# Three PSUM banks for dt, two softplus steps on GpSimd, and 64-row spreads in a selective scan

## The chip, the cores and the metric

The program runs on 8 NeuronCores of one Trainium2 chip, each with its own inputs and without exchange between them: two cores share a batch element, and each computes the whole Mamba block for it and then half of the rows of the attention block. The time is the device time in microseconds (us) of the slowest core. Engines are named as in the profile: PE (TensorE), DVE (VectorE), ACT (ScalarE), POOL (GpSimd), SP (SyncE, whose queue issues all DMAs here).

## The reference

A layer norm, a Mamba block with an MLP behind it, then an attention block. What matters here is the selective scan and what feeds it, for 1024 tokens, 512 channels and 32 states per channel:

```python
dt = jax.nn.softplus(dt_raw @ dt_proj_w.T + dt_proj_b)     # 512 channels
x, Bm = jnp.repeat(...), jnp.repeat(...)                   # 128 -> 512 channels
A = -jnp.exp(A_log)                                        # 512 x 32
def step(h, inp):
    x_t, dt_t, B_t, C_t = inp
    dA = jnp.exp(dt_t[..., None] * A)
    h = dA * h + (dt_t * x_t)[..., None] * B_t[:, :, None, :]
    y = jnp.einsum('bgpn,bgn->bgp', h, C_t)
    return (h, y)
```

## The kernel before

`stage12` holds the projection and the scan. The tokens are cut into two halves of TT = 512. A tile w is 128 rows, four channels by 32 states, times one half of the tokens; 128 tiles make a half (HALF_TILES), 32 tiles (TILES) one block `it` of 128 channels. A loop on each engine goes over w = 0 to 255, and everything else of the stage is hung on tile numbers: with t the half and i = w mod 128.

For tile w the engines do this. PE spreads dt and dt*x of the tile's four channels over 128 rows by a matmul with a 0/1 matrix (`spread_dt`, L885, into `dt_ps[:, w % 2]`; `spread_dtx`, L899, into one of two banks of `dtx_ps`). The values come as head and tail parts, 64 channels in 128 rows, in `dt_in` and `dtx_in`. ACT turns dt into the decay by Exp in place (L580). DVE multiplies dtx by B into a ring of five (`spread_b`, L700) and scans (`scan`, L717) into h, a ring of eight. POOL multiplies h by C (L430), and PE sums four tiles' products over the states (`sum_group`, L907, "the gather") into `y_ps`. In the second half each fourth tile (w % 4 == 3, "pooled") has its dtx copied by ACT (L589) and multiplied by POOL (L401) in place of DVE.

The orders. PE in iteration w: dt of w, dtx of w+1 (for a pooled tile four iterations ahead), then for w % 4 == 1 a gather, then a product (three matmuls, L36 to L38) or a transposition if one is set for the tile. DVE in iteration w: dtxB of w, scan of w-1, then small work. dt of w waits until the scan of w-2 is done, since it writes that scan's bank; dtx waits for the reader of its bank two uses before. POOL waits, at each w % 4 == 0, for the gather of two groups before.

The small work of the first half is the projection of both halves' tokens (products of `OUTS`, in two banks `o_ps`), brought out by ACT, and the softplus of 128 channels at a time, eight blocks, one ahead of the loop and seven in it at tiles given by `SOFT_*` behind the tile of its product: ACT Exp (+2), DVE adds one (+3), ACT Ln (+4, L491, which needs another table than Exp), DVE a guard and the error of 1+e (+5, `soft_error`, L683 and L684), ACT Exp of minus the log (+6, L495), the product with the error on DVE (+7, L224), three steps on POOL (+8 to +10, L226 to L231), rounded heads by ACT (+14, L502) and tails by DVE (+15, L688, L689). SP stores the four parts in eight DMAs and loads them for a block `it` spread over rows. The small work of the second half is the output projection, gate and norm of the first half's tokens and, from tile 64 of it, the MLP's first sets (`SETS_AT`).

PSUM has eight banks, all in use: `uy_ps` two (transpositions, and y), `o_ps` two, `dt_ps` two, `dtx_ps` two.

## Time and profile before

| | us |
|---|---|
| time, median of 3 runs | 1067.68 (1066.74 to 1090.06) |
| the profiled execution's own time | 1071.33 |
| its span on the slowest core (7) | 1069.6 |
| spans of the eight cores | 1052.8 to 1069.6 |
| granted clock of PE, the eight cores | 0.841 to 0.854 |
| busy on core 7: PE, DVE | 806.4, 768.6 |
| busy on core 7: POOL, ACT | 603.2, 462.6 |
| first scan, last scan starts | 68.1, 626.2 |

The profile is one execution on the slowest core. Busy time is a share of the whole span, though the scan is only a little over half of it, so tables by stretch say more than the totals. A busy PE is not PE at its peak: the ends of matmuls are modelled, and a matmul's record overlaps the next.

### The profile page before, as it was taken

How to read it: one execution, taken by the hardware profiler on the slowest of the kernel's cores; microseconds unless marked ns; L12 is line 12 of the kernel's file. 1: busy time of each engine (PE TensorE's matmuls, PEld its weight loads, DVE VectorE, ACT ScalarE, POOL GpSimd, SP SyncE). 2: the span in 40 equal slices, each digit the busy share in tenths (PEclk: the TensorE clock that was granted, in tenths of full speed). 3: DMA queues.
4: the chain of work that ended last, by engine and by line, in shares of the span. 5: the costliest groups of instructions: out<-in, count | busy, mean ns of one | idle time of the engine just before them, and what ended most of it. 6: DMA issues, size and time to landing. Idle time of an engine off the chain costs nothing. (4 is left out here: it accounts for less than half of the span.)

```text
span 1069.6 us, 10408 instructions; the slowest of 8 cores (1052.8 to 1069.6 us)
## 1 busy us (share of the span) xinstructions
PE 806.4 (75%) x3420; PEld 484.2 (45%) x3420; DVE 768.6 (72%) x937; ACT 462.6 (43%) x742; POOL 603.2 (56%) x413
## 2 busy tenths in 40 slices
PE   1548757778866776877888847979789994399698
PEld 1424334334422223433444425867668783255355
DVE  5259999999999979988889846174655513466854
ACT  4334754554643453466565634233234210134252
POOL 3027567667767767788898945232322754044553
PEclk9868987868956656968899977999999997679699
DMA  6351633254172361410510028332331336917001
GB/s 169 118 109 49 159 83 82 82 111 111 53 148 80 63 163 39 99 50 24 144 40 30 1 70 291 93 89 89 118 112 46 131 135 179 217 37 189 21 1 40
DMA packets 75269, 103.34 MB, mean 97 GB/s; under 512 B 7376, under 2 KB 34256, under 8 KB 75216
## 3 DMA queue, kind: packets, MB, share of 16 engines
q1 hardware_dynamic: 75216, 102.68, 36.3%
q8 instruction: 27, 0.44, 0.2%
q14 instruction: 26, 0.21, 0.1%
HBM read 72.18 MB, written 28.31 MB: 94 GB/s over the span
## 5 line engine op out<-in xcount | busy, mean ns | idle before, releaser
L430 POOL TENSOR_TENSOR s_hc<-s_h,s_C_in 128x512 f32<-128x512 f32 x256 | 336.3, 1331 | 169.2 <-DVE s_h L717 88.8
L580 ACT ACTIVATE s_dt_ps<-s_dt_ps,s_negA 128x512 f32<-128x512 f32 x256 | 168.4, 662 | 267.6 <-PE s_dt_ps L885 267.2
L885 PE MATMUL s_dt_ps<-s_dt_in,s_spread 128*128 128x512 f32 x256 | 141.6, 557 | 115.0 <-DVE s_h L717 113.7
L717 DVE TENSOR_TENSOR_SCAN s_h<-s_dt_ps,s_carry,s_dtxB 128x512 f32<-128x512 f32 x128 | 161.8, 1271 | 28.0 <-issue 27.9
L700 DVE TENSOR_TENSOR s_dtxB<-s_dtx_ps,s_B_in 128x512 f32<-128x512 f32 x224 | 149.8, 669 | 29.6 <-PE s_dtx_ps L899 29.0
L885 PEld LDWEIGHTS s_dt_ps<-s_dt_in,s_spread 128*128 128x128 f32 x256 | 57.0, 223 | 220.9 <-DVE s_h L717 198.4
L717 DVE TENSOR_TENSOR_SCAN s_h<-s_dt_ps,s_dtxB 128x512 f32<-128x512 f32 x128 | 154.6, 1208 | 0.2 <-DVE s_dtxB L700 0.2
L899 PE MATMUL s_dtx_ps<-s_dtx_in,s_spread 128*128 128x512 f32 x256 | 119.3, 487 | 36.6 <-DMA s_B_in<-B_s 24.1
L1283 POOL TENSOR_TENSOR s_w_tail<-s_raw,s_w_head 128x1536 fp32r<-128x1536 f32 (+1 forms) x20 | 58.9, 2952 | 126.6 <-ACT s_w_head L1172 108.4
L907 PE MATMUL s_uy_ps<-s_hc,s_gather 128*32 128x512 f32 x512 | 92.1, 800 | 3.3 <-POOL s_hc L430 3.3
L1930 POOL TENSOR_TENSOR s_row_sum<-s_row_sum,s_prob 128x1536 f32<-128x1536 f32 (+1 forms) x12 | 46.4, 3870 | 79.1 <-PE s_y_ps L2101 66.8
L899 PEld LDWEIGHTS s_dtx_ps<-s_dtx_in,s_spread 128*128 128x128 f32 x256 | 59.6, 233 | 53.3 <-issue 24.5
L1985 DVE TENSOR_REDUCE s_mx<-s_s_ps 128x1 f32<-128x512 f32 (+1 forms) x80 | 45.5, 595 | 30.9 <-PE s_s_ps L2065 25.0
L36 PE MATMUL s_o_ps<-x_head,in_w_head 128*128 128x512 f32 x136 | 61.8, 454 | 4.8 <-DVE s_dt_w_tail L792 3.8
L37 PE MATMUL s_o_ps<-x_tail,in_w_head 128*128 128x512 f32 x136 | 56.9, 418 | 0.0
L401 POOL TENSOR_TENSOR s_dtxB<-s_x_repeated,s_B_in 128x512 f32<-128x512 f32 x32 | 41.5, 1296 | 27.3 <-PE s_uy_ps L907 19.3
L36 PE MATMUL s_gu_ps<-x_head,s_w_head 128*128 128x512 f32 x112 | 46.7, 417 | 13.2 <-ACT s_gate_up_squares L1249 9.0
L2085 PE MATMUL s_e_ps<-s_q_stack,s_k_stack 98*128 98x512 f32 (+3 forms) x128 | 46.6, 427 | 12.8 <-DMA s_q_stack<-s_nm_t 12.8
L38 PE MATMUL s_o_ps<-x_head,in_w_tail 128*128 128x512 f32 x136 | 55.7, 410 | 0.0
L2062 PE MATMUL s_s_ps<-s_k_stack,s_q_stack 96*128 96x512 f32 (+1 forms) x80 | 40.0, 534 | 16.6 <-DMA s_k_stack<-k_s 13.6
L36 PE MATMUL s_acc_ps<-s_w_head,in_w_head 128*128 128x512 f32 x88 | 36.6, 416 | 14.5 <-POOL s_w_tail L1283 13.8
L36 PEld LDWEIGHTS s_o_ps<-x_head,in_w_head 128*128 128x128 f32 x136 | 27.9, 205 | 41.7 <-issue 30.8
(328 smaller groups left out, 1590.6 us busy)
## 6 DMA issues: line engine op xcount, KB each, us to landing
s_C_in<-C_s SPq DMA_DIRECT2D x32, 256.0 KB, 7.1
s_k_stack<-k_s SPq DMA_DIRECT2D x9, 512.0 KB, 14.8
dt_s<-s_parts SPq DMA_DIRECT2D x32, 128.0 KB, 2.4
dtx_s<-s_parts SPq DMA_DIRECT2D x32, 128.0 KB, 2.5
s_dt_in<-dt_s SPq DMA_DIRECT2D x8, 512.0 KB, 6.1
...
```

Source lines behind the costliest of these rows:

```text
L36: nc.tensor.matmul(out, w_head, x_head, start=first, stop=False)
L37: nc.tensor.matmul(out, w_head, x_tail, start=False, stop=False)
L38: return nc.tensor.matmul(out, w_tail, x_head, start=False, stop=last)
L430: nc.gpsimd.tensor_tensor(hc[:, w % 8], h[:, w % 8], C_in[:, it % 2, v % 4], ALU.mult).then_inc(multiplied, 1)
L580: nc.scalar.activation(decay(w), dt_ps[:, w % 2], ACT.Exp, scale=negA[:, i:i + 1]).then_inc(exp_done, 1)
L700: nc.vector.tensor_tensor(dtxB[:, w % BRING], dtx_ps[:, POSITION[w] % 2], B_in[:, it % 2], ALU.mult).then_inc(b_done, 1)
L717: nc.vector.tensor_tensor_scan(h[:, w % 8], decay(w), dtxB[:, w % BRING], start, ALU.mult, ALU.add).then_inc(scanned, 1)
L885: nc.tensor.matmul(dt_ps[:, w % 2], spread[:, sel], dt_in[:, u, half, :], start=True, stop=True).then_inc(dt_ready, 1)
L899: nc.tensor.matmul(dtx_ps[:, n % 2], spread[:, sel], dtx_in[:, u, half, :], start=True, stop=True).then_inc(dtx_ready, 1)
L907: last = nc.tensor.matmul(y_ps[STATE * r:STATE * (r + 1), :], gather[:, q], hc[:, (GROUP * g + r) % 8], start=q == 0, stop=q == TILES // G ...
L1283: nc.gpsimd.tensor_tensor(tail, source, head.bitcast(F32), ALU.subtract).then_inc(w_ready, 1)
L2085: nc.tensor.matmul(e_ps[:, hh, cols], k_st[0:QK + 2, it, hh, P * blk:P * (blk + 1)], q_st[0:QK + 2, it, hh, first_query(blk):OWN], start=T ...
```

## The change

Five edits, all in `stage12`.

1. **Banks.** `dt_ps` gets a third bank, so dt of w waits for the scan of w-3. The transpositions move out of `uy_ps` into `o_ps`; those of the way back (`BACK_AT`) use two banks instead of three, and the last two are one tile later.
2. **Order on PE.** dt of w+1 is issued in iteration w, behind dtx of w+1.
3. **Softplus.** The error is split in two: ACT makes (1+e)-1 by a Copy behind Ln, and POOL subtracts (+5). The product with the error moves to POOL too (+7). DVE keeps the guard.
4. **Spreads.** dt sits in rows 0 to 63 and dtx in rows 64 to 127 of one tile `both_in`, 32 channels' heads and tails each, so each spread is a matmul over 64 rows. Four stores of 128 rows replace eight of 64, and four loads of 32 rows replace two of 128; the 0/1 matrix is half as wide.
5. ACT brings outputs ahead of the transposed rows' copy in the same tile.

```diff
-    SOFT_EXP, SOFT_ONE, SOFT_LN, SOFT_ERROR, SOFT_INV, SOFT_SPLIT, SOFT_HEADS, SOFT_TAILS = 2, 3, 4, 5, 6, 7, 14, 15
+    SOFT_EXP, SOFT_ONE, SOFT_LN, SOFT_GUARD, SOFT_ERROR, SOFT_INV, SOFT_SPLIT, SOFT_HEADS, SOFT_TAILS = 2, 3, 4, 5, 5, 6, 7, 14, 15
-    BACK_AT = (57, 58, 59, 61)
+    BACK_AT = (57, 58, 60, 62)
-        dt_in = sb("dt_in", [P, 2, 2, TT], F32R)
-        dtx_in = sb("dtx_in", [P, 2, 2, TT], F32R)
+        both_in = sb("both_in", [P, 2, REP, TT], F32R)
-        uy_ps = ps("uy_ps", [P, 2, TT])
-        y_ps = uy_ps[:, 1, :]
+        y_ps = ps("y_ps", [P, TT])[:, :]
-        dt_ps = ps("dt_ps", [P, 2, TT])
+        dt_ps = ps("dt_ps", [P, 3, TT])
-        back_bank = lambda c: o_ps[:, c % 3, :] if c % 3 < 2 else uy_ps[:, 0, :]
-        u_bank = lambda t, s: uy_ps[:, 0 if t else s % 2, :]
+        back_bank = lambda c: o_ps[:, c % 2, :]
+        u_bank = lambda s: o_ps[:, s % 2, :]
...
             if step == 0:
-                ops.tensor_tensor(inv_w, inv_w, one_e, ALU.mult).then_inc(soft, 1)
+                ops.tensor_tensor(one_e, one_e, mag, ALU.mult).then_inc(soft, 1)
...
+        def soft_error(ops, eng, t, m):
+            eng.wait_ge(soft, SOFT_STEPS * (NC * t + m) + 5)
+            ops.tensor_tensor(mag, inv_w, mag, ALU.subtract).then_inc(soft, 1)
...
-                    for n, name in enumerate(("dt_s", "dtx_s")):
-                        for part in range(2):
-                            for half in range(2):
-                                sp.dma_start(d[name][m, half, 64 * part:64 * part + 64, tok],
-                                             parts[64 * half:64 * half + 64, 2 * n + part, :]).then_inc(parts_stored, 16)
+                    for n in range(4):
+                        sp.dma_start(d["both_s"][m, n, :, tok], parts[:, n, :]).then_inc(parts_stored, 16)
...
-                    sp.dma_start(dt_in[:, u].bitcast(F32), d["dt_s"][k, :, :, tok].rearrange("h r t -> r h t")).then_inc(loaded[u], 16)
-                    sp.dma_start(dtx_in[:, u].bitcast(F32), d["dtx_s"][k, :, :, tok].rearrange("h r t -> r h t")).then_inc(loaded[u], 16)
+                    for n in range(4):
+                        rows = slice(STATE * n, STATE * (n + 1))
+                        sp.dma_start(both_in[rows, u].bitcast(F32),
+                                     d["both_s"][k, n, :, tok].rearrange("(a r) t -> r a t", r=STATE)).then_inc(loaded[u], 16)
...
                     nc.scalar.activation(log_w, one_e, ACT.Ln).then_inc(soft, 1)
+                    nc.scalar.activation(inv_w, one_e, ACT.Copy, bias=-1.0).then_inc(soft, 1)
...
-                    nc.scalar.activation(inv_w, log_w, ACT.Exp, scale=-1.0).then_inc(soft, 1)
+                    nc.scalar.activation(one_e, log_w, ACT.Exp, scale=-1.0).then_inc(soft, 1)
...
                     nc.vector.scalar_tensor_tensor(log_w, one_e, 1.0, log_w, ALU.is_gt, ALU.mult).then_inc(soft, 1)
-                    nc.vector.scalar_tensor_tensor(one_e, one_e, 1.0, mag, ALU.subtract, ALU.subtract).then_inc(soft, 1)
...
-                    if w >= 2:
-                        pe.wait_ge(scanned, w - 1)
-                    nc.tensor.matmul(dt_ps[:, w % 2], spread[:, sel], dt_in[:, u, half, :], start=True, stop=True).then_inc(dt_ready, 1)
+                    if w >= 3:
+                        pe.wait_ge(scanned, w - 2)
+                    nc.tensor.matmul(decay(w), spread[0:64, q], both_in[0:64, u, r, :], start=True, stop=True).then_inc(dt_ready, 1)
...
-                    nc.tensor.matmul(dtx_ps[:, n % 2], spread[:, sel], dtx_in[:, u, half, :], start=True, stop=True).then_inc(dtx_ready, 1)
+                    nc.tensor.matmul(dtx_ps[:, n % 2], spread[64:P, q], both_in[64:P, u, r, :], start=True, stop=True).then_inc(dtx_ready, 1)
...
                 spread_dtx(0)
+                spread_dt(0)
                 for w in range(UP * HALF_TILES):
                     t, i = divmod(w, HALF_TILES)
-                    spread_dt(w)
                     for v in SPREADS[w]:
                         spread_dtx(v)
+                    if w + 1 < UP * HALF_TILES:
+                        spread_dt(w + 1)
```

PE around tile 202 of the second half, before: the first row is dt of tile 201, the last dt of tile 203 and the two dtx behind it (`s1_` is the stage's prefix).

```order
L885 MATMUL s1_dt_ps<-s1_dt_in,s1_spread 128x512
L899 MATMUL s1_dtx_ps<-s1_dtx_in,s1_spread 128x512
L907 MATMUL s1_uy_ps<-s1_hc,s1_gather 32x512 x4
L36 MATMUL s1_o_ps<-x_head,in_w_head 128x512
L37 MATMUL s1_o_ps<-x_tail,in_w_head 128x512
L38 MATMUL s1_o_ps<-x_head,in_w_tail 128x512
L885 MATMUL s1_dt_ps<-s1_dt_in,s1_spread 128x512
L36 MATMUL s1_o_ps<-x_head,in_w_head 128x512
L37 MATMUL s1_o_ps<-x_tail,in_w_head 128x512
L38 MATMUL s1_o_ps<-x_head,in_w_tail 128x512
L885 MATMUL s1_dt_ps<-s1_dt_in,s1_spread 128x512
L899 MATMUL s1_dtx_ps<-s1_dtx_in,s1_spread 128x512 x2
```

The same place in the changed kernel: the first row is dtx of tile 202, the second dt of tile 202, and the last dt of tile 204.

```order
L903 MATMUL s1_dtx_ps<-s1_both_in,s1_spread 128x512
L889 MATMUL s1_dt_ps<-s1_both_in,s1_spread 128x512
L911 MATMUL s1_y_ps<-s1_hc,s1_gather 32x512 x4
L36 MATMUL s1_o_ps<-x_head,in_w_head 128x512
L37 MATMUL s1_o_ps<-x_tail,in_w_head 128x512
L38 MATMUL s1_o_ps<-x_head,in_w_tail 128x512
L889 MATMUL s1_dt_ps<-s1_both_in,s1_spread 128x512
L36 MATMUL s1_o_ps<-x_head,in_w_head 128x512
L37 MATMUL s1_o_ps<-x_tail,in_w_head 128x512
L38 MATMUL s1_o_ps<-x_head,in_w_tail 128x512
L903 MATMUL s1_dtx_ps<-s1_both_in,s1_spread 128x512 x2
L889 MATMUL s1_dt_ps<-s1_both_in,s1_spread 128x512
```

dt of 202 stood behind the gather and a product; now it stands ahead of them.

DVE in the first softplus block of the loop, before: from the scan of tile +4 to the product with the error (L224), with the semaphores that each row waits for.

```order
L717 SCALAR_TENSOR_TENSOR s1_h<-s1_dt_ps,s1_dtxB 128x512 [waits s1_exp_done,s1_b_done]
L683 SCALAR_TENSOR_TENSOR s1_softplus<-s1_softplus 128x512 [waits s1_soft]
L684 SCALAR_TENSOR_TENSOR s1_softplus<-s1_softplus 128x512
L700 TENSOR_TENSOR s1_dtxB<-s1_dtx_ps,s1_B_in 128x512 [waits s1_scanned,s1_dtx_ready]
L717 SCALAR_TENSOR_TENSOR s1_h<-s1_dt_ps,s1_dtxB 128x512 [waits s1_exp_done,s1_b_done]
L700 TENSOR_TENSOR s1_dtxB<-s1_dtx_ps,s1_B_in 128x512 [waits s1_scanned,s1_dtx_ready]
L717 SCALAR_TENSOR_TENSOR s1_h<-s1_dt_ps,s1_dtxB 128x512 [waits s1_exp_done,s1_b_done]
L224 TENSOR_TENSOR s1_softplus<-s1_softplus 128x512 [waits s1_soft]
```

L684 and L224 are gone from DVE. POOL in the same block of the changed kernel, where L432 is the product of h and C, L234 the error, L222 the product with it, and the three behind are the steps that POOL had:

```order
L432 TENSOR_TENSOR s_hc<-s_h,s_C_in 128x512 x7
L234 TENSOR_TENSOR s_softplus<-s_softplus 128x512
L432 TENSOR_TENSOR s_hc<-s_h,s_C_in 128x512 x2
L222 TENSOR_TENSOR s_softplus<-s_softplus 128x512
L432 TENSOR_TENSOR s_hc<-s_h,s_C_in 128x512
L224 TENSOR_TENSOR s_softplus<-s_softplus 128x512
L432 TENSOR_TENSOR s_hc<-s_h,s_C_in 128x512
L226 TENSOR_TENSOR s_softplus<-s_softplus 128x512
L432 TENSOR_TENSOR s_hc<-s_h,s_C_in 128x512
L229 TENSOR_TENSOR s_softplus<-s_softplus,s_x_repeated 128x512
```

Five instructions of softplus stand between POOL's products in six tiles where three stood.

## Rows read from the trace of the kernel before

**Rows 1.** Stretches of the scan, core 7: busy us of each engine (instructions), clock, DMA.
```profile
68.00:353.00 285.00, 212.47 (x748) 107.66 (x747) 275.25 (x326) 149.31 (x250) 191.95 (x148) 0.80 0.39 92
353.00:500.00 147.00, 110.09 (x348) 48.34 (x347) 132.29 (x147) 73.17 (x119) 112.01 (x87) 0.72 0.32 79
500.00:628.00 128.00, 106.48 (x427) 55.19 (x426) 112.99 (x124) 81.15 (x119) 116.26 (x92) 0.96 0.17 46
```

**Rows 2.** Waits of DVE, 68 to 353 us: who, for whom, total us, times, longest.
```profile
DVE s_dtxB L700 <- PE s_dtx_ps L899: 8.8, 9, 1.9
```

**Rows 3.** Waits of DVE, 353 to 628 us.
```profile
DVE s_h L717 <- issue: 27.9, 18, 5.0
```

**Rows 4.** Timeline at 562 us: start, duration, engine, line, instruction, [idle before <- releaser].
```profile
562.02 1.27 DVE L717 TENSOR_TENSOR_SCAN s_h<-s_dt_ps,s_carry,s_dtxB 128x512 f32<-128x512 f32 x1
...
562.58 1.94 PE L907 MATMUL s_uy_ps<-s_hc,s_gather 128*32 128x512 f32 x8
...
563.79 0.68 DVE L700 TENSOR_TENSOR s_dtxB<-s_dtx_ps,s_B_in 128x512 f32<-128x512 f32 x1
564.39 1.27 DVE L717 TENSOR_TENSOR_SCAN s_h<-s_dt_ps,s_carry,s_dtxB 128x512 f32<-128x512 f32 x1
...
565.58 0.39 PE L885 MATMUL s_dt_ps<-s_dt_in,s_spread 128*128 128x512 f32 x1
...
566.01 0.66 ACT L580 ACTIVATE s_dt_ps<-s_dt_ps,s_negA 128x512 f32<-128x512 f32 x1 [3.09 <-PE s_dt_ps L885]
...
566.76 1.28 DVE L717 TENSOR_TENSOR_SCAN s_h<-s_dt_ps,s_carry,s_dtxB 128x512 f32<-128x512 f32 x1 [1.10 <-issue]
```

**Rows 5.** Timeline at 387 us, ACT's Silu and the scan behind it.
```profile
390.27 1.91 ACT L513 ACTIVATE s_x_rows<-s_x_rows 128x2048 f32<-128x2048 f32 x1 [1.70 <-DMA s_x_rows<-z_s]
392.19 1.28 ACT L580 ACT_TABLE_LOAD   x1
...
394.24 1.28 DVE L717 TENSOR_TENSOR_SCAN s_h<-s_dt_ps,s_carry,s_dtxB 128x512 f32<-128x512 f32 x1 [4.98 <-issue]
```

**Rows 6.** Source lines of softplus: duration ns min/median/max, first and last start.
```profile
L684 DVE SCALAR_TENSOR_TENSOR s_softplus<-s_softplus x8: 680/1766/1778, 40.6 to 312.1; 128x512 f32<-128x512 f32 x8
L224 DVE TENSOR_TENSOR s_softplus<-s_softplus x8: 658/659/693, 42.0 to 317.3; 128x512 f32<-128x512 f32 x8
L683 DVE SCALAR_TENSOR_TENSOR s_softplus<-s_softplus x8: 658/663/1578, 40.0 to 311.6; 128x512 f32<-128x512 f32 x8
L689 DVE TENSOR_TENSOR s_parts<-s_softplus,s_parts x8: 679/1214/1774, 46.7 to 333.9; 128x512 fp32r<-128x512 f32 x8
L226 POOL TENSOR_TENSOR s_softplus<-s_softplus x7: 1270/1284/1305, 89.2 to 321.0; 128x512 f32<-128x512 f32 x7
```

**Rows 7.** Waits of POOL, 353 to 628 us.
```profile
POOL s_dtxB L401 <- PE s_uy_ps L907: 19.3, 18, 1.9
```

**Rows 8.** Timeline of PE at 571 us, around a gather at full clock.
```profile
571.21 0.40 PE L899 MATMUL s_dtx_ps<-s_dtx_in,s_spread 128*128 128x512 f32 x1
571.53 1.06 PE L907 MATMUL s_uy_ps<-s_hc,s_gather 128*32 128x512 f32 x8
...
572.87 0.39 PE L37 MATMUL s_o_ps<-x_tail,in_w_head 128*128 128x512 f32 x1
573.10 0.39 PE L38 MATMUL s_o_ps<-x_head,in_w_tail 128*128 128x512 f32 x1
```

**Rows 9.** Timeline of the start: ACT's table, the stores, a C_in load, DVE's first instruction.
```profile
39.95 1.28 ACT L495 ACT_TABLE_LOAD   x1
...
47.36 2.37 SPq L262 DMA_DIRECT2D dt_s<-s_parts  x4
49.78 2.46 SPq L262 DMA_DIRECT2D dtx_s<-s_parts  x4
...
58.44 0.42 SPq L291 DMA_DIRECT2D s_C_in<-C_s  x1
...
66.72 1.48 DVE L700 TENSOR_TENSOR s_dtxB<-s_dtx_ps,s_B_in 128x512 f32<-128x512 f32 x2 [19.38 <-PE s_dtx_ps L899]
```

91 lines of the change are left out of this document (47 added, 44 removed).

## The prediction

> **What bounds the kernel now.** I read the page's forty slices first: VectorE (DVE) is at 8 or 9 tenths in nearly every slice from the fourth to the twenty-third. That is the scan over 256 tiles; the sections behind it have other limits and are not touched. The table of stretches [rows 1] splits the scan into three: the first half (68 to 353 us, tiles 0 to 127) has DVE busy for 275.25 of 285 us, so there every microsecond of DVE counts. In the second half DVE is busy 132.29 of 147 us and 112.99 of 128 us. GpSimd (POOL) is at 116.26 of 128 us in the last stretch: nobody can go far below 116 us there unless POOL's work shrinks, and it doesn't.
>
> The waits of DVE come next. In the first half it waits 8.8 us in all, for the spread of dtx [rows 2]. In the second half it waits 27.9 us in 18 places, all in front of a scan and put down to "issue", that is, to nothing the profile names [rows 3]. One such place shows the cause [rows 4]. The scan that starts at 566.76 us is tile 4k+2. Its dt spread may start once the scan of two tiles earlier (562.02, ended 563.2) has freed its bank, but TensorE (PE) is then in the gather of four tiles, 1.94 us long, and runs it and three matmuls of a product before the spread at 565.58. ScalarE's Exp on it starts at 566.01, and the scan waits 1.10 us for that. So the wait is for the Exp, behind a spread that is late because PE works in order. The longest wait, 4.98 us, has another cause [rows 5]: ScalarE waits for z, runs Silu for 1.91 us and loads the Exp table again (1.28 us) before the next Exp.
>
> **Parts of the change, one by one.**
>
> *Work taken from DVE.* Of the eight softplus blocks one is ahead of the loop and seven are in it. In the loop DVE loses the error (L684, median 1766 ns) and the product (L224, median 659 ns) [rows 6]. The next instruction starts about 0.08 us before the record of the last one ends (563.79 to 564.39 is 0.60 us for a record of 0.68), so 7 x (1.766 + 0.659) - 14 x 0.08 = 15.9 us. The first stretch is DVE-bound, so I take all of it.
>
> *Work given to POOL and ScalarE.* POOL gets 14 instructions of 1.284 us, 18 us, where it has 285 - 191.95 = 93 us idle. Locally it is tight: at +5 and in tiles +7 to +10 of a block POOL now has 2.57 us of work, against 1.79 us for DVE's bare pair of dtxB and scan (0.60 + 1.19 in [rows 4]). Step by step from scan +5, POOL ends at 2.57, 3.85, 6.42, 8.99, 11.55 and 14.12 us, and scan +10 is at 5 x 1.79 = 8.95: the last product is there 5.2 us after scan +10. With the two rounding copies on ScalarE, 1.3 us, that is 6.5 us; the tails on DVE follow scan +14, 7.2 us after scan +10. So it is hidden, by 0.7 us; where DVE doesn't wait for the tails' copies itself, ScalarE's next Exp does, and without that cover each block would cost 1 to 3 us. The Copy on ScalarE (about 0.66 us, as an Exp in [rows 4]) lies behind Ln and in front of the Exp table load, and the third bank gives ScalarE one tile more of lead, so I take nothing for it in the loop.
>
> *What remains on DVE.* L684 at 680 ns alone and 1766 ns in the loop shows a wait of 1.1 us inside the instruction. It starts right behind L683, when POOL has just begun a product of its own. L683, nearly always first, takes 663 ns; once it took 1578, and L689 ranges from 679 to 1774 [rows 6]. With POOL busier, guard and tails will meet this more often: between 0 and 7 us over seven blocks; I take +2. The Trainium skill (SBUF — State Buffer, in its section on ports) says that VectorE instructions with two SBUF inputs and GpSimd instructions share one port pair, and that the second to start is blocked for the whole of the first. By that rule the full 1.1 us would be paid by each remaining instruction that comes second, which is the upper end of this term; the rows, where most are short, speak for the lower.
>
> *Third bank, and dt one tile early.* dt of tile w+1 now needs the scan of w-2 and stands ahead of gather and product of tile w. Release and deadline move apart by one tile, 1.79 us. Seventeen of the 18 waits are (27.9 - 4.98)/17 = 1.35 us on average, so they should go; the Silu wait should shrink from 5.0 to 3.2. What is late next? In 353 to 500 us DVE is idle 14.7 us; with 3.2 us of Silu left and 3.5 us for other things I take -8. In 500 to 628 us the floor is POOL's 116.3 and DVE's 113, coupled through the h ring and the pooled dtxB; POOL also waits for gathers, 19.3 us in the half [rows 7]. I take 122 us, -6. Together -14, between -3 (POOL fills the gap) and -23 (all but Silu go). In the first half, of 8.8 us for dtx, which now stands ahead of the dt wait, I take -3 (0 to -8.8).
>
> *64 rows.* Same columns, so I take the same streaming time: at full clock matmuls start 0.23 us apart (572.87 for the second behind the gather, and 573.10 for the next) [rows 8]. What the trace doesn't show is a change between 64-row and 128-row use. The nearest is the change to 32 output columns and back: from the dtx matmul at 571.21, one start distance later would be 571.44; L36 streams from 572.87 - 0.23 = 572.64. In between are 1.20 us, of which I take about 0.85 as the gather itself, so 0.17 us a switch. Two new ones in a tile with a product make +0.35 us. PE then needs 5 x 0.23 + 1.20/4 + 0.35 = 1.80 us for such a tile at full clock, against 122/64 = 1.91. It fits, narrowly; that is why I took 122 and not 118, and -3 and not -6 above.
>
> *Start.* The Copy sits ahead of the Exp table load at 39.95: +0.5 us. Eight stores of the parts (47.36 to 52.24, 0.6 us each to issue) become four of 256 KB at 0.42 us, as for C_in: the last is issued some 3 us earlier, but the same 1 MB has to land, so I take -2.4. Two more loads ahead of B_in add 0.9 us. DVE's first instruction is at 66.72. Sum -1 (between -4 and +2) [rows 9].
>
> *Way back.* The last transposition goes from tile 61 to 62 and its tail on DVE to 65, while the first set product is still in tile 64 on PE, ahead of the next spreads. Once, 0 to 2 us; +1. The turns in o_ps at tile 36 wait for the last bring, under 2 us, with dt 37 already issued: nothing.
>
> **Sum.** -15.9 + 2 - 14 - 3 - 1 + 1 = -30.9 us against the profiled execution's 1071.33: 1040.4. The median of the runs, 1067.68, is 3.65 us lower; by that the forecast is 1037 us, 2.9% faster. Sections behind the scan start earlier by the same amount and keep their length.
>
> **Rivals.**
> *POOL takes the waits over.* The last stretch keeps 128 us because POOL at 91% plus its waits for gathers can't go faster, the middle gains little, and the seven blocks pay for late POOL products and stretched tails: -15.9 + 5 - 4 + 1 = -14, so 1054 us. For it: [rows 1], POOL 116.26. Against it: POOL waits 11.7 us of 128 there, and in the middle stretch 35 of 147.
> *All goes well.* -15.9 - 8.8 - 23 - 3 + 1 = -50: 1018 us. Against it: POOL's floor.
> *The switches make PE the bound (the slower side).* There are 79 tiles with a product in the first half and 80 in the second. PE's idle time is (285 - 212.47)/128 = 0.57 us per tile and (128 - 106.48)/64 = 0.34 us. With 0.35 us a switch, 0.70 a tile, the excess is 79 x 0.13 + 80 x 0.36 = 39 us; where PE is the bound DVE's saving is worth nothing, and the other tiles give back 8: 1099 us. It decides from about 0.25 us a switch. For it: a lone matmul's record is 0.50 and not 0.40 us already. Against it: 0.17 by [rows 8]. The Trainium skill (TensorEngine Tiling (Array Packing), Key Properties) says that a change of tiling mode, other than a change of tile, drains the engine. By that rule each tile with a product drains twice more; which of the two sizes a drain has, no row of before tells.
> *The change does not do what it says:* dt could still come late, if scan w-2 isn't what freed it. The waits would stay, DVE's saving would not: about 1053 us, held by the same chance as the first rival.
>
> **How the numbers follow.** Forecast 0.58 (own range 1026 to 1046 from the ends of its terms), POOL or waits that stay 0.23 (1054), all well 0.09 (1018), switches 0.10 (1099). The range leaves out the last and the far end of the third: 1019 to 1058. About 2% (21 us) is what a measurement of this kernel can tell from no change: faster holds forecast and all well, and a little of the POOL case, 0.69; same 0.22; slower 0.09.
>
> **What would show it.** Right: DVE busy in the scan lower by some 16 us, no L684 of 1766 ns; the waits before scans in the second half down from 27.9 to under 10 us, the Silu one still over 3; DVE's wait for dtx under 6; POOL over 94% in the last stretch; first scan at 67 us. Wrong: gaps of over 0.25 us around 64-row matmuls and DVE waiting for spreads; PE clock much under 0.80, 0.72 and 0.96 in the three stretches; guard and tails at 1.7 us each time; ScalarE waiting for POOL's product at +14 and DVE behind it.

## The result, and the profile after

The changed kernel takes 1052.55 us (median of 4 runs) against 1069.1 us of the kernel before on the same chip; the ratio is 0.984, with a 95% interval of 0.980 to 0.987. Ratios, here and below, are of executions in the faster of the program's two states: one in four of each kernel here (1060.41 and 1090.06 us) had a die at a lower clock and is left out of them. The change makes the kernel 1.6% faster, some 17 us, where 31 were forecast. Its profiled execution took 1052.35 us; the rows below are of its slowest core, core 1, with a span of 1050.6 us.

The first view is the table of stretches, cut where the scan's first half ends and where VectorE's instruction counts are those of before (146 and 125 against 147 and 124 in [rows 1]); columns as there.

```profile
63.00:341.00 278.00, 240.93 (x748) 99.23 (x746) 265.16 (x311) 152.62 (x257) 207.28 (x162) 0.70 0.36 95
341.00:480.00 139.00, 104.29 (x335) 37.35 (x335) 129.38 (x146) 72.28 (x118) 108.41 (x84) 0.62 0.32 84
480.00:607.00 127.00, 112.14 (x442) 49.80 (x438) 116.88 (x125) 83.40 (x121) 118.10 (x93) 0.92 0.18 46
```

The first half went from 285 to 278 us. DVE is busy 265.16 instead of 275.25 us there, 10 less and not 14, and PE 240.93 instead of 212.47. The middle stretch lost the 8 us forecast, the last one 1 us instead of 6, with POOL at 118.10 of 127 us, 93%. The granted clock fell from 0.80, 0.72 and 0.96 to 0.70, 0.62 and 0.92.

The waits of DVE, first to 341 us, then from 341 to 607 us, and behind them POOL's in the second half (who, for whom, total us, times, longest).

```profile
DVE s_dtxB L705 <- PE s_dtx_ps L903: 11.2, 15, 1.6
```

```profile
DVE s_dtxB L705 <- PE s_dtx_ps L903: 11.2, 9, 3.4
DVE s_h L722 <- issue: 8.4, 8, 4.9
...
POOL s_dtxB L403 <- PE s_y_ps L911: 14.5, 16, 1.9
```

In the second half the waits before scans went from 27.9 [rows 3] to 8.4 us, and of these 4.9 are the one behind Silu [rows 5]. The forecast had that one shrink to 3.2. In place of the others there is a wait for dtx, 11.2 us, which before was 0.8 us, once: DVE still waits where PE is late, at another instruction. In the first half core 1 waits 11.2 us for dtx against 8.8 [rows 2], but it is the worst of the eight cores. Their median went from 8.4 (6.0 to 9.9) to 6.2 us (4.8 to 11.2).

The lines of softplus that are left on DVE, in the first half (busy us, mean ns); the first is the first tail of the kernel before (68 to 353 us), the others are of the changed kernel. A tail is what a value loses when it is rounded to its head; DVE gets it by a subtraction, from operands in SBUF alone.

```profile
L688 DVE TENSOR_TENSOR s_parts<-s_softplus,s_parts 128x512 fp32r<-128x512 f32 x7 | 7.9, 1124 | 0.0
...
L693 DVE TENSOR_TENSOR s_parts<-s_softplus,s_parts 128x512 fp32r<-128x512 f32 x7 | 12.6, 1795 | 0.0
L694 DVE TENSOR_TENSOR s_parts<-s_softplus,s_parts 128x512 fp32r<-128x512 f32 x7 | 9.0, 1292 | 0.0
L689 DVE SCALAR_TENSOR_TENSOR s_softplus<-s_softplus 128x512 f32<-128x512 f32 x7 | 5.6, 793 | 0.0
```

The 1766 ns error and the product are gone. Guard (L689) and second tail (L694) stand as before (792 and 1294 ns in the same view there). The first tail, L693, has grown from 1124 to 1795 ns on average. Its single durations show why the mean says little:

```profile
L693 DVE TENSOR_TENSOR s_parts<-s_softplus,s_parts x8: 666/929/4002, 46.1 to 320.3; 128x512 fp32r<-128x512 f32 x8
```

The timeline of the longest one (start, duration, engine, line), DVE, POOL and ACT one after the other:

```profile
319.15 1.21 DVE L722 TENSOR_TENSOR_SCAN s_h<-s_dt_ps,s_dtxB 128x512 f32<-128x512 f32 x1
320.28 4.00 DVE L693 TENSOR_TENSOR s_parts<-s_softplus,s_parts 128x512 fp32r<-128x512 f32 x1
324.20 0.68 DVE L694 TENSOR_TENSOR s_parts<-s_softplus,s_parts 128x512 fp32r<-128x512 f32 x1
...
317.57 1.27 POOL L229 TENSOR_TENSOR s_softplus<-s_softplus,s_x_repeated 128x512 f32<-128x512 f32 x1
318.80 4.94 POOL L432 TENSOR_TENSOR s_hc<-s_h,s_C_in 128x512 f32<-128x512 f32 x4
...
319.41 0.61 ACT L509 ACTIVATE s_parts<-s_softplus 128x512 fp32r<-128x512 f32 x1
```

The tail's input, ScalarE's second rounding copy, was ready at 320.02. The tail starts at 320.28 and ends at 324.28, 0.54 us after POOL's run of four products ends (318.80 + 4.94 = 323.74). POOL had fallen behind the scans and made them up back to back. The tail did not get in between them, although a boundary lay every 1.24 us. It is no single case: on the eight cores 25 of the 56 first tails of the loop outlast one or two boundaries between POOL's instructions in this way, against 4 of 56 before.

The slowest of eight cores sets the time, and the unchanged sections behind the scan took 431 to 454 us, by core and kernel. So I compare the stages by the median over the eight cores of the profiled execution: start of the first scan, from there to the first scan of the second half, from there to the last scan of all, and what follows. The second halves of the nine kernels with third bank and new order lie between 261.2 and 262.6 us; I read nothing from a difference under 1.5 us.

| kernel | start | first half | second half | rest | time against before (interval) |
|---|---|---|---|---|---|
| before | 65.7 | 284.5 | 269.6 | 437.6 | 1 |
| changed | 61.5 | 274.0 | 262.6 | 440.6 | 0.984 (0.980 to 0.987) |
| e1_full_rows | 62.4 | 269.1 | 262.2 | 442.6 | 0.981 (0.974 to 0.987) |
| e2_soft_only | 66.2 | 277.9 | 269.4 | 438.9 | 0.995 (0.991 to 0.999) |
| e3_bank_only | 65.5 | 277.1 | 262.1 | 439.1 | 0.988 (0.983 to 0.994) |
| e4_rows_only | 61.2 | 287.6 | 278.2 | 442.4 | 1.012 (1.005 to 1.019) |
| e5_spaced | 61.4 | 275.0 | 262.4 | 438.7 | 0.981 (0.975 to 0.988) |
| e6_spaced_full | 62.1 | 268.8 | 261.2 | 441.9 | 0.979 (0.971 to 0.987) |
| e7_no_rows | 66.5 | 267.4 | 262.0 | 439.1 | 0.979 (0.974 to 0.985) |
| e8_order_back | 62.5 | 275.1 | 275.4 | 439.9 | 0.996 (0.992 to 1.000) |
| e9_order_only | 66.5 | 306.9 | 267.7 | 437.4 | 1.022 (1.017 to 1.027) |
| e10_late_full | 62.2 | 267.4 | 262.2 | 440.1 | 0.973 (0.968 to 0.978) |
| e11_late_rows | 61.8 | 270.4 | 262.4 | 441.9 | 0.978 (0.973 to 0.983) |
| e12_product_back | 61.3 | 278.8 | 261.6 | 438.6 | 0.990 (0.980 to 0.999) |

So the change gave 4.2 us at the start, 10.5 in the first half and 7.0 in the second.

In the second half DVE's waits for scans and dtx together fell by more than those 7 us, in the median core from 27.9 to 17.2. About as much as is missing went into instructions that nobody changed: the seven tails of the MLP's sets in the last stretch, here before (core 7) and changed (core 1).

```profile
L780 DVE TENSOR_TENSOR in_w_tail<-s_softplus,in_w_head 128x512 fp32r<-128x512 f32 x7 | 7.5, 1071 | 0.5 <-ACT in_w_head L554 0.5
...
L785 DVE TENSOR_TENSOR in_w_tail<-s_softplus,in_w_head 128x512 fp32r<-128x512 f32 x7 | 9.9, 1416 | 0.0
```

In the median core they grew from 7.5 to 12.3 us, the longest to 3.65 us, as the softplus tails did.

### The profile page after: what moved, and what is told of

Its sections match the earlier page's. It is cut to its first block and busy times, and to the rows that moved or that the text cites. A ratio compares the mean times of both kernels' runs of the same rounds, so it can differ in the third digit from the quotient of the medians.

```text
span 1050.6 us, 10404 instructions; the slowest of 8 cores (1031.8 to 1050.6 us)
## 1 busy us (share of the span) xinstructions
PE 837.1 (80%) x3420; PEld 459.1 (44%) x3420; DVE 758.4 (72%) x923; ACT 467.6 (45%) x750; POOL 616.5 (59%) x429
## 5 line engine op out<-in xcount | busy, mean ns | idle before, releaser
L432 POOL TENSOR_TENSOR s_hc<-s_h,s_C_in 128x512 f32<-128x512 f32 x256 | 334.4, 1325 | 140.1 <-DVE s_h L722 60.6
L903 PE MATMUL s_dtx_ps<-s_both_in,s_spread 64*128 64x512 f32 x256 | 147.2, 609 | 82.7 <-DVE s_dtxB L705 62.9
L889 PE MATMUL s_dt_ps<-s_both_in,s_spread 64*128 64x512 f32 x256 | 162.5, 636 | 18.2 <-DVE s_h L722 18.2
L705 DVE TENSOR_TENSOR s_dtxB<-s_dtx_ps,s_B_in 128x512 f32<-128x512 f32 x224 | 150.2, 671 | 37.0 <-PE s_dtx_ps L903 36.7
L903 PEld LDWEIGHTS s_dtx_ps<-s_both_in,s_spread 64*128 64x128 f32 x256 | 55.9, 235 | 182.7 <-DVE s_dtxB L705 113.7
L911 PE MATMUL s_y_ps<-s_hc,s_gather 128*32 128x512 f32 x512 | 97.9, 849 | 2.5 <-POOL s_hc L432 2.5
L889 PEld LDWEIGHTS s_dt_ps<-s_both_in,s_spread 64*128 64x128 f32 x256 | 59.0, 231 | 74.8 <-DVE s_h L722 66.2
L36 PE MATMUL s_o_ps<-x_head,in_w_head 128*128 128x512 f32 x136 | 76.5, 562 | 6.6 <-DVE s_dt_w_tail L797 3.8
L37 PE MATMUL s_o_ps<-x_tail,in_w_head 128*128 128x512 f32 x136 | 61.8, 454 | 0.0
L38 PE MATMUL s_o_ps<-x_head,in_w_tail 128*128 128x512 f32 x136 | 61.2, 450 | 0.0
L2091 PE MATMUL s_e_ps<-s_q_stack,s_k_stack 98*128 98x512 f32 (+3 forms) x128 | 47.6, 435 | 10.1 <-DMA s_q_stack<-s_nm_t 10.1
L2068 PE MATMUL s_s_ps<-s_k_stack,s_q_stack 96*128 96x512 f32 (+1 forms) x80 | 41.5, 552 | 15.9 <-DMA s_k_stack<-k_s 12.3
L403 POOL TENSOR_TENSOR s_dtxB<-s_x_repeated,s_B_in 128x512 f32<-128x512 f32 x32 | 41.2, 1286 | 22.0 <-PE s_y_ps L911 14.5
L36 PE MATMUL s_acc_ps<-s_w_head,in_w_head 128*128 128x512 f32 x88 | 36.3, 413 | 13.9 <-POOL s_w_tail L1289 13.2
## 6 DMA issues: line engine op xcount, KB each, us to landing
s_k_stack<-k_s SPq DMA_DIRECT2D x9, 512.0 KB, 13.4
```

What stands on the lines that cost most here:

```text
L36: nc.tensor.matmul(out, w_head, x_head, start=first, stop=False)
L37: nc.tensor.matmul(out, w_head, x_tail, start=False, stop=False)
L38: return nc.tensor.matmul(out, w_tail, x_head, start=False, stop=last)
L432: nc.gpsimd.tensor_tensor(hc[:, w % 8], h[:, w % 8], C_in[:, it % 2, v % 4], ALU.mult).then_inc(multiplied, 1)
L705: nc.vector.tensor_tensor(dtxB[:, w % BRING], dtx_ps[:, POSITION[w] % 2], B_in[:, it % 2], ALU.mult).then_inc(b_done, 1)
L889: nc.tensor.matmul(decay(w), spread[0:64, q], both_in[0:64, u, r, :], start=True, stop=True).then_inc(dt_ready, 1)
```

## Experiments: the three parts apart

**The 64 rows undone.** Everything of the change stays, but both spreads take 128 rows, with zeros in the selection where the other half's rows lie.

```diff
-nc.tensor.matmul(decay(w), spread[0:64, q], both_in[0:64, u, r, :], ...
+nc.tensor.matmul(decay(w), spread[:, q], both_in[:, u, r, :], ...
-nc.tensor.matmul(dtx_ps[:, n % 2], spread[64:P, q], both_in[64:P, u, r, :], ...
+nc.tensor.matmul(dtx_ps[:, n % 2], spread[:, 8 + q], both_in[:, u, r, :], ...
```

> The changed kernel with one thing different: both spreads run over all 128 rows of the array again, on the same tile both_in and the same stores and loads; the 0/1 matrix is zero in the rows that a spread doesn't want. Theory A (the 64-row use lowers PE's granted clock, 0.80 to 0.70 in the first stretch on the shown core, and puts two more changes of array use into each tile with a product): the clock in the first stretch comes back to about 0.80, DVE's wait for dtx there falls from 11 us to under 5, and the time falls by 6 to 12 us, to about 1043 us. Theory B (the loss is on DVE, whose tails wait behind GpSimd's instructions, and the clock falls because the spreads wait less): the clock stays near 0.75 and the time stays within 4 us of the changed kernel's.

Measured: ratio 0.981; first half 4.9 us shorter than in the changed kernel, second half equal (262.2 against 262.6). The medians of the dies in the view of cores, before, changed, and with full rows:

```profile
die 0 (median of its cores): 1056.5 us, clock 0.849
die 1 (median of its cores): 1060.5 us, clock 0.845
```

```profile
die 0 (median of its cores): 1037.0 us, clock 0.812
die 1 (median of its cores): 1033.9 us, clock 0.817
```

```profile
die 0 (median of its cores): 1036.9 us, clock 0.846
die 1 (median of its cores): 1038.2 us, clock 0.848
```

The clock is back with the rows, and the wait for dtx in the first half fell from 6.2 to 1.1 us in the median core. The time did not follow as theory A had it: 0.981 against 0.984, some 3 us and not 6 to 12, with intervals that overlap. So clock and wait speak for A, and the 5 us of the median core are seen in the stage, not in the whole time.

What does a change between 64 and 128 rows cost? At full clock, core 1 of the changed kernel and then with full rows, from the last matmul of one product to the first of the next:

```profile
238.41 0.39 PE L38 MATMUL s_o_ps<-x_head,in_w_tail 128*128 128x512 f32 x1
238.72 0.50 PE L903 MATMUL s_dtx_ps<-s_both_in,s_spread 64*128 64x512 f32 x1
238.73 0.50 PE L889 MATMUL s_dt_ps<-s_both_in,s_spread 64*128 64x512 f32 x1
239.16 0.50 PE L36 MATMUL s_o_ps<-x_head,in_w_head 128*128 128x512 f32 x1
```

```profile
86.76 0.39 PE L38 MATMUL s_o_ps<-x_head,in_w_tail 128*128 128x512 f32 x1
86.99 0.39 PE L903 MATMUL s_dtx_ps<-s_both_in,s_spread 128*128 128x512 f32 x1
87.22 0.40 PE L889 MATMUL s_dt_ps<-s_both_in,s_spread 128*128 128x512 f32 x1
87.46 0.40 PE L36 MATMUL s_o_ps<-x_head,in_w_head 128*128 128x512 f32 x1
```

With 128 rows the starts are 0.23 us apart. With 64 rows the way in takes 0.31 us and the way out 0.43, so the two changes cost 0.08 + 0.20 = 0.28 us; but the two spreads, in different halves of the array, start together and save 0.23 us. The whole way is 0.75 us against 0.70. At the lower clock the two ways take 0.56 and 0.72 us where 128 rows take 0.43 each, and the pair saves 0.43: no difference. So the 64 rows cost PE next to nothing where both spreads are ready at once; a spread that goes alone pays for its changes.

**The softplus edit alone** (error and product on POOL, the added Copy on ScalarE; two banks, old order, 128 rows):

```diff
-ops.tensor_tensor(inv_w, inv_w, one_e, ALU.mult).then_inc(soft, 1)      # VectorE, step 0
+ops.tensor_tensor(one_e, one_e, mag, ALU.mult).then_inc(soft, 1)        # GpSimd, step 0
+eng.wait_ge(soft, SOFT_STEPS * (NC * t + m) + 5)
+ops.tensor_tensor(mag, inv_w, mag, ALU.subtract).then_inc(soft, 1)      # GpSimd
```

> The kernel before with the softplus edit alone (error and product on GpSimd, Copy on ScalarE); banks, order and spreads as before. My forecast priced this edit at -15.9 + 2 = -14 us. Theory B says that GpSimd falls behind in each block and then runs its products back to back, so that DVE's first tail (L688, 7.9 us over seven in the kernel before) takes 12 to 15 us: then the edit gives -8 to -11 us, ratio about 0.991. Theory A leaves the edit its whole value: -14 us, ratio 0.987, and tails as before.

Measured: ratio 0.995, first half 277.9, 6.6 us less than before and not some 14; start and second half as before. First and second tails of the seven blocks together took 22.9 us in the median core against 17.1 before (the first ones 8.7 to 19.3 us by core against 6.8 to 8.2). And a wait before scans came into the first half, 3.9 us in the median core (2.6 to 5.2) where before had 0.2. On core 1, the sum and then its longest place, with ScalarE's Exp ahead of the scan:

```profile
DVE s_h L725 <- DVE s_dtxB L708: 3.4, 6, 1.0
...
228.45 0.66 ACT L589 ACTIVATE s_dt_ps<-s_dt_ps,s_negA 128x512 f32<-128x512 f32 x1
...
229.20 1.22 DVE L725 TENSOR_TENSOR_SCAN s_h<-s_dt_ps,s_dtxB 128x512 f32<-128x512 f32 x1 [0.96 <-DVE s_dtxB L708]
```

The product named had ended at 228.24; what ended last was the Exp, at 229.11. ScalarE had Ln, the new Copy (226.52, 0.61 us) and the table load (227.15, 1.28 us) ahead of it, and so it is in five of core 1's seven places. Without the error on DVE the scan is there sooner, and with the Copy the Exp is later. The second half's waits, which this part doesn't touch, are those of before:

```profile
DVE s_h L725 <- issue: 25.7, 18, 3.0
```

**Third bank and order alone** (softplus and rows as before):

```diff
-dt_ps = ps("dt_ps", [P, 2, TT])
+dt_ps = ps("dt_ps", [P, 3, TT])
...
-    spread_dt(w)
     for v in SPREADS[w]:
         spread_dtx(v)
+    if w + 1 < UP * HALF_TILES:
+        spread_dt(w + 1)
```

> The kernel before with the third bank, dt one tile early and the transpositions in o_ps alone. My forecast priced this at -14 - 3 + 1 = -16 us, ratio 0.985, with the waits in front of scans in the second half down from 27.9 us to under 10. Theory A: with 128-row spreads nothing spoils it, so it gives the full 16 us and the granted clock stays near 0.80 and 0.83 in the halves. Theory B: the clock falls to about 0.76 here too, and the gain is 8 to 10 us.

Measured: ratio 0.988; first half 7.4 us and second half 7.5 us shorter than before. DVE's waits, in the first half and then in the second:

```profile
DVE s_dtxB L699 <- PE s_dtx_ps L899: 2.3, 4, 0.7
```

```profile
DVE s_h L716 <- issue: 12.0, 10, 6.0
DVE s_dtxB L699 <- PE s_dtx_ps L899: 3.8, 2, 2.2
```

The sum, 14.9 us by stages, is near the 16 of the forecast, but that is partly luck: the second half gave 7.5 us where 14 - 1 = 13 were booked, the first half 7.4 where 3 were. In the first half the wait for dtx all but goes with 128 rows, in the median core from 8.4 to 1.9 us. In the second half the tails of the MLP's sets take 15.8 us instead of 7.5.

**The rows alone** (new stores, loads and selections; two banks, old order, old softplus):

```diff
-nc.tensor.matmul(dt_ps[:, w % 2], spread[:, sel], dt_in[:, u, half, :], ...
+nc.tensor.matmul(decay(w), spread[0:64, q], both_in[0:64, u, r, :], ...
```

> The kernel before with the 64-row spreads and their stores and loads alone. Forecast: only the start, about -1 us plus the half microsecond of the Copy that isn't here. Measured start of the changed kernel: the first scan is some 4 us earlier. Theory A: clock lower by 0.04 or more in both halves, DVE's waits for the spreads up, and the time 5 to 15 us over the kernel before in spite of the earlier start. Theory B: -3 to -5 us, clock as before.

Measured, as theory A had it: slower, 1.012; start 4.5 us earlier, first half 3.1 and second half 8.6 us longer. In the second half DVE's waits before scans grew from 27.9 to 34.0 us:

```profile
DVE s_h L715 <- issue: 34.0, 21, 4.9
```

The three parts add up in the first half (-6.6 - 7.4 + 3.1 = -10.9, measured -10.5) and do not in the second (-0.2 - 7.5 + 8.6 = +0.9, measured -7.0): once dt is early, the slower PE is hidden there, as the kernel with full rows also says (262.2 against 262.6).

**The stores and loads.** In this kernel the whole part on rows is undone and the rest kept; against e1_full_rows and e6_spaced_full it differs at the start only in how the parts are stored and loaded.

```diff
-for n in range(4):
-    sp.dma_start(d["both_s"][m, n, :, tok], parts[:, n, :]).then_inc(parts_stored, 16)
+for n, name in enumerate(("dt_s", "dtx_s")):
+    for part in range(2):
+        for half in range(2):
+            sp.dma_start(d[name][m, half, 64 * part:64 * part + 64, tok], ...
```

> The changed kernel with the part on rows undone entirely: dt and dtx stored and loaded as before, spreads of 128 rows with 16 selections, steps of eight tiles as before; softplus and three banks kept. The whole result is computed. Differs from the kernel with full rows only in the stores, loads and the order of the channels. If the start's gain of 4.2 us comes from the stores and loads (4 stores of 128 rows in place of 8 of 64), the first scan comes at 65 to 66.5 us in the median core, against 62.4 with full rows; if it comes from elsewhere, at 61 to 63. First half as with full rows (268 to 271 us), second 261 to 263; granted clock 0.83 to 0.86. Whole time 0.980 to 0.985.

Measured: 0.979, first scan at 66.5 us against 62.4 and 62.1 with the new stores and loads, halves as with full rows. So the gain at the start, 4.2 us where the forecast had 1, comes with the new stores and loads. The sync queue's rows, changed kernel and this one:

```profile
47.43 1.78 SPq L263 DMA_DIRECT2D both_s<-s_parts  x4
```

```profile
46.49 2.37 SPq L266 DMA_DIRECT2D dt_s<-s_parts  x4
48.91 2.48 SPq L266 DMA_DIRECT2D dtx_s<-s_parts  x4
```

The last store is issued 2.2 us earlier (49.2 against 51.4). Where the other 2 us come from, their landing or the loads behind them, I did not separate.

## Experiments: bank and order apart

**Three banks, old order.** The changed kernel, with the spread of dt for tile w at the head of iteration w again:

```diff
-spread_dt(0)
 for w in range(UP * HALF_TILES):
+    spread_dt(w)
     for v in SPREADS[w]:
         spread_dtx(v)
-    if w + 1 < UP * HALF_TILES:
-        spread_dt(w + 1)
```

> The changed kernel with three banks, 64 rows and the new softplus, but TensorE's spread of dt for scan w issued again at the head of the scan's own iteration, in place of one iteration earlier. The whole result is computed. If the third bank alone hides what 64 rows cost in the second half, the second half stays at 262 to 264 us. If it is the earlier issue that does (the Exp of scan w waits for a spread that is queued behind the previous iteration's group sum), the second half goes to 268 to 272 us with scans' waits as in the kernel before; first half 275 to 278 against 274.0. Whole time: bank alone 0.983, earlier issue 0.990 to 0.995.

Measured: 0.996. The second half is 275.4 us, 12.8 us longer than in the changed kernel, the first 275.1 against 274.0. The waits in the second half are back:

```profile
DVE s_h L722 <- issue: 24.4, 18, 3.4
```

The third bank alone lets the spread start earlier, but PE doesn't come to it: it stands behind the group sum and the product of the iteration before, as [rows 4] show. The half is even 5.8 us longer than before, over the 268 to 272 that the theory of the earlier issue had. The kernel with the rows alone loses 8.6 us here, so that this is again their price is likely, but not tried by itself. The tails of the MLP's sets are at 7.4 us again: 12 us or more they take only in the kernels with third bank and new order together.

**Two banks, new order.** The kernel before, with nothing but the order of the spreads changed (the same lines the other way).

> The kernel before, with TensorE's spread of dt for scan w + 1 issued at the end of iteration w (after that iteration's dtx spreads, ahead of its group sum), as in the changed kernel, but still with two banks for dt: the spread then stands on TensorE's queue until scan w - 1 has released its bank. The whole result is computed. Theory C (the earlier issue is all that the second half needs; in the trace of the kernel with the order put back, DVE's scans wait 24.4 us in 18 places again): second half 262 to 265 us in the median core against 269.6 before, first half 277 to 281 against 284.5, whole time 0.987 to 0.992 of the kernel before. Rival (the earlier issue needs the third bank: with two, TensorE stands still at each spread until the scan ahead is done, and the group sums and products behind it come later): second half 268 to 274 us, first half 284 to 290, whole time 0.998 to 1.01.

Measured: 1.022, slower, and in the first half by 22 us; in the second 1.9 us shorter. The rival had the direction, not the size. On core 1 DVE waits for PE in the first half. PE stands in front of the spread of dt, for the scan that holds the bank, 135.5 us over both halves; but that alone says little, as it did so before, too (third row, 68 to 640 us of core 1 as well). What is new is what stands behind it: POOL waits for gathers 73.5 us in the first half, up to 5.1 us at a time, against 22.0 before.

```profile
DVE s_dtxB L700 <- PE s_dtx_ps L899: 27.7, 27, 2.5
```

```profile
PE s_dt_ps L885 <- DVE s_h L717: 135.5, 170, 4.9
...
PE s_dt_ps L885 <- DVE s_h L717: 110.5, 108, 3.8
...
POOL s_hc L430 <- PE s_uy_ps L907: 73.5, 26, 5.1
```

Behind that spread in PE's queue are the group sum, the product and the next dtx, which now wait with it. So neither half of this part works alone: the bank lets the early spread go without a wait, and the early place lets it profit from the bank.

## Experiments: what the softplus edit gives back

**POOL's products spaced.** The last four products at steps 7, 9, 11, 13 in place of 7 to 10, heads and tails one step later:

```diff
-SOFT_SPLIT, SOFT_HEADS, SOFT_TAILS = 7, 14, 15
+SOFT_SPLITS, SOFT_HEADS, SOFT_TAILS = (7, 9, 11, 13), 15, 16
```

> The changed kernel with GpSimd's four last softplus products at steps 7, 9, 11 and 13 after the block's dt in place of 7, 8, 9, 10, and the heads and tails one step later (15 and 16). The whole result is computed. Theory B (the first tail of a block waits because GpSimd, behind by then, issues several instructions in a row and VectorE finds no gap between them): with a product only at every other scan GpSimd stays close to the scans, so the first tails of the seven blocks fall from 14 us (median core of the changed kernel's trace) to 5 to 9 us, and the first half, from the first scan to the last scan's start of that half, from 274.0 to 266 to 270 us. Rival (the tail waits for its own data, the heads of ScalarE, or simply for GpSimd's share of the ports, which spacing does not change): tails stay at 12 to 16 us and the first half at 273 to 275 us. Second half and start unchanged by both (262.6 and 61.5 us, within 2). Whole time against the kernel before: B 0.976 to 0.982, rival 0.983 to 0.986.

Measured: first half 275.0, nothing gained. The first tails did fall, from 13.9 to 10.7 us in the median core, between the two theories (5 to 9, 12 to 16); none is longer than 1.83 us, and none outlasts a boundary of POOL's. But 5.2 to 6.1 us of waits for the heads came in their place. With both spreads on 128 rows in addition:

> As the kernel with spaced products, and in addition both spreads take all 128 rows again (a second set of eight selections with zeros in the other half's rows), with the stores, loads and the tile order of the changed kernel. The whole result is computed. Theory A (use of 64 rows lowers the granted clock and costs a gap at each change) and theory B (tails) together: granted clock of the cores 0.83 to 0.86, first half 262 to 267 us (269.1 with the full rows alone, less what the tails give, 3 to 7), second half 260 to 263, start 61 to 63; whole time 0.968 to 0.978 of the kernel before, the fastest of all so far. Rival (the two gains are the same wait seen twice, VectorE late, and do not add): first half 268 to 270, whole time 0.980.

Measured: 0.979, clock 0.853 to 0.865, first half 268.8 us as with full rows alone. One block of core 1, ACT's head and then DVE's tail:

```profile
311.76 0.63 ACT L508 ACTIVATE s_parts<-s_softplus 128x512 fp32r<-128x512 f32 x1 [4.49 <-POOL s_softplus L230]
...
312.94 1.78 DVE L693 TENSOR_TENSOR s_parts<-s_softplus,s_parts 128x512 fp32r<-128x512 f32 x1 [1.79 <-ACT s_parts L509]
```

The chain on POOL ended too late for the heads. The two gains did not add, as the rival had it.

**The same with the last product two steps earlier** (steps 7, 8, 10, 11; heads and tails at 15 and 16), first with 128 rows, then with 64:

```diff
-SOFT_SPLITS = (7, 9, 11, 13)
+SOFT_SPLITS = (7, 8, 10, 11)
```

> The changed kernel with both spreads on all 128 rows, and GpSimd's four last softplus products at steps 7, 8, 10 and 11, heads and tails at 15 and 16. The whole result is computed. In the kernel with the products at 7, 9, 11 and 13 the first tails waited 6.2 us in 5 places for ScalarE's heads, and these 4.49 us for GpSimd's last product, which ended at 311.7 us: too late for the heads, not a port. With the last product two steps earlier (some 3.7 us) the tails should find their heads done: theory B2 (the chain of six GpSimd products is simply long, and the tail pays its end as a wait): waits for L509 under 1 us, first tails 10 to 12 us, first half 262 to 265 us in the median core, whole time 0.972 to 0.978 of the kernel before. Rival (whatever the place, GpSimd runs behind the scans, and the tail pays the same as a wait or as port time): first tails 15 to 19 us, first half 267 to 270, whole time 0.978 to 0.982.

> The same places of softplus's steps (7, 8, 10, 11; heads and tails 15 and 16) with the spreads on 64 rows as in the changed kernel: the changed kernel but for these numbers. The whole result is computed. Theory B2: first half 268 to 271 us against 274.0 in the changed kernel, 5 us over that of the kernel with 128 rows (theory A), whole time 0.977 to 0.982. Rival of B2: first half 273 to 275, whole time 0.981 to 0.985. If 64 rows cost nothing once the tails are in place, first half equal to that with 128 rows within 1.5 us. Granted clock 0.80 to 0.82 in either case.

Measured: with 128 rows 0.973, first half 267.4 us; with 64 rows 0.978, first half 270.4, 3.0 us more, with a clock of 0.795 to 0.822 against 0.842 to 0.868. The waits for the heads are gone, and the first tails are long again, with 128 rows 13.4 to 17.2 us for seven (15.6 in the median core), with 64 rows 9.6 to 15.9 (12.8). With 128 rows, core 1:

```profile
L693 DVE TENSOR_TENSOR s_parts<-s_softplus,s_parts x8: 660/2512/3541, 44.3 to 308.6; 128x512 fp32r<-128x512 f32 x8
```

So in the kernel with 128 rows the first half is the rival's (267.4), and so are the tails: as a wait or as a longer instruction, they pay. The whole time, 0.973, lies in the theory's range; the stages don't show why, so it speaks for neither. With 64 rows the first half is 3.6 us shorter than in the changed kernel, in the theory's range, so the new places are worth something there and nothing that can be told with 128 rows (1.7 us under e1_full_rows, and equal to e7_no_rows, which has the old places).

**The product back on DVE.** The last kernel with 128 rows, but step 7's product on DVE; only the error has moved.

```diff
-if after in SOFT_SPLITS:
+if after in SOFT_SPLITS[1:]:
     split_softplus(nc.gpsimd, pool, half, m, SOFT_SPLITS.index(after))
...
+if after == SOFT_SPLITS[0]:
+    split_softplus(nc.vector, dve, half, m, 0)
```

> The kernel with 128 rows and softplus's steps at 7, 8, 10, 11, heads and tails at 15 and 16, but the product of step 7 on VectorE again, as in the kernel before: of the softplus only the error has moved to GpSimd. The whole result is computed. In the kernel with these places the first tails took 15.5 us for seven blocks in the median core (0.66 us each where GpSimd is quiet would be 4.6), against some 7.1 before the softplus was moved. Theory D (the tails pay for GpSimd's backlog: with a chain of six instructions it is two to three instructions behind when the tail comes, and issues them in a row): with one product fewer the tails fall to 9 to 12 us, VectorE's own product costs 4.1 to 4.6 us, and the first half stays within 1.5 us of that kernel's 267.4. Rival (the tail's price hangs on its place in the row, not on how much GpSimd has): tails stay at 14 to 17 us, first half 270.5 to 272.5. Second half and start as there (262.2, 62.2), whole time 0.973 to 0.978 by D, 0.977 to 0.982 by the rival.

Measured: 0.990; the first tails fell from 15.6 to 7.8 us, more than theory D had, both tails together from 22.4 to 17.9, about the 17.1 of before. So they do hang on how far GpSimd is behind; whether by its missing product or by VectorE being slower ahead of them, this run does not tell, as it changed both. But the first half is 278.8 us, 11.4 us longer, beyond both theories. DVE's lines on core 1 show what neither theory had:

```profile
L694 DVE TENSOR_TENSOR s_parts<-s_softplus,s_parts 128x512 fp32r<-128x512 f32 x7 | 11.2, 1604 | 0.0
L223 DVE TENSOR_TENSOR s_softplus<-s_softplus 128x512 f32<-128x512 f32 x7 | 11.1, 1591 | 5.4 <-POOL s_softplus L235 5.4
L693 DVE TENSOR_TENSOR s_parts<-s_softplus,s_parts 128x512 fp32r<-128x512 f32 x7 | 6.8, 972 | 0.0
```

The product now needs POOL's error, waits for it 5.4 us in all, and then takes 1591 ns instead of 659, because POOL has just begun an instruction when it starts. On core 3 (DVE, then POOL):

```profile
267.74 1.75 DVE L223 TENSOR_TENSOR s_softplus<-s_softplus 128x512 f32<-128x512 f32 x1 [0.92 <-POOL s_softplus L235]
...
266.41 1.29 POOL L235 TENSOR_TENSOR s_softplus<-s_softplus 128x512 f32<-128x512 f32 x1
267.66 1.28 POOL L433 TENSOR_TENSOR s_hc<-s_h,s_C_in 128x512 f32<-128x512 f32 x1
```

POOL's instruction begins at 267.66, DVE's at 267.74, and DVE's ends at 269.49, 0.55 us behind POOL's end at 268.94. Here an instruction of DVE that follows one of POOL by a semaphore meets POOL's next one, on each core in six of the seven blocks (1.73 to 1.76 us; once 0.66). 11.1 + 5.4 us for the product less 4.5 for the tails are 12.0, near the 11.4. Moving product and error together, as the change did, avoids this.

## Why the prediction was right or wrong

**Sign and range: right; size: about half.** 1052.55 us is inside 1019 to 1058; the forecast was 1037. The mechanisms it named acted; several terms of its sum were mis-sized. The prediction took 2% as what can be told from no change and gave 0.69 to more than that; the 1.6% measured are clear of zero, yet fall under its "same", 0.22. And the time is nearer to the rivals at 1054 and 1053 us than to the forecast. Of the first, stretched tails (+5) and a last stretch that keeps its length came true, a middle stretch that gains little and waits that stay did not; that its number fits is luck, as the 4 us at the start, which it did not have, are in it.

**Softplus, -15.9 + 2: the second term failed.** The work did leave DVE (no L684 of 1766 ns, no product). The step that failed is "What remains on DVE", +2 us: it took the stretched instructions of before as a share of single POOL instructions, 1.1 us each. The softplus edit alone gave 6.6 us of 15.9. The tails took 5.8 of it back (17.1 to 22.9 us), and 4.8 in the changed kernel; they lasted up to 4.0 us, through several POOL instructions. The count of POOL's backlog (last product 5.2 us behind scan +10) was close enough for the heads, but stopped there: what POOL does after the product, the products h times C it owes, was not followed. The 3.5 us that are left of 15.9 - 5.8 - 6.6 fit the new waits before scans, 3.9 us against 0.2, behind the Copy and the table load. The prediction took nothing for the Copy because the third bank would cover it, and there it was right: in the changed kernel these waits are 0.8 us in the median core.

The Trainium skill (SBUF — State Buffer, "Who interferes with whom") says that the one that starts first gets the shared pair for the whole instruction and the other blocks fully. The trace agrees for the rows of 1.75 to 1.8 us, where DVE starts 0.08 us behind POOL and ends 0.55 us behind POOL's end. At 320.28 us it is not enough: DVE was passed over at two boundaries between POOL's instructions, so the 1.1 us for each instruction that the prediction priced by that rule are not the upper end.

**Third bank and order, -14 - 3 + 1: half failed.** The middle stretch gave its 8 us. The last gave 1 instead of 6, and in the median core the second half gave 7.0 (7.5 with this part alone). The waits before scans fell under 10 us as forecast. What failed is the last stretch: the forecast let 128 us go down to 122, close to POOL's 116. On the cores shown DVE's waits there fell from 16.9 to 10.1 us, of which 7.0 are a new wait for dtx, and its busy time rose from 112.99 to 116.88 us, 2.4 of that in the tails of the MLP's sets; no term stood for either. POOL is at 118.10 of 127 us there, but its waits for gathers, which the first rival named, are in the middle stretch, 12.5 of 14.5 us. So POOL acts here by stretching DVE's tails; that it bounds the stretch as a whole is not shown. The -3 for dtx in the first half was too little for the part alone (8.4 to 1.9 us in the median core) and nearly right for the whole kernel (8.4 to 6.2), because the 64 rows keep 5 us of that wait.

**64 rows: the price of a switch was about right, what follows was not.** The text took 0.35 us for a tile with a product, found PE fast enough and booked nothing. The two changes cost 0.28 us at full clock, 0.14 each, so the rival of 1099 us, from 0.25 us for each, is out, as the time itself says. What the text had wrong is "same streaming time": two spreads that are neighbours start together, which saves 0.23 us, in 132 to 143 of 256 tiles on the cores of the changed kernel. But the part costs the clock (0.85 to 0.81 over the kernel, 0.80 to 0.70 in the first half) and, by four pairs of kernels (before and e4, changed and e1, e5 and e6, e11 and e10), 3.0 to 6.2 us in the first half; alone also 8.6 us in the second. "PE clock much under 0.80" was on the list of signs, and no term went with it.

**Start, -1: mis-sized.** 4.2 us, with the new stores and loads. **Way back, +1:** not seen on its own.

**The sum by stages:** forecast -16.9, -13 and -1 (start last); measured -10.5, -7.0 and -4.2, and +3.0 in sections that didn't change and scatter by more than that. Too much of the softplus and the last stretch was booked, too little of the start.
